# GpSimd's sums of the softmax weights in operations of 512 columns instead of 1,024

### What does this kernel compute?

```python
def _L0_conv_ref(x, qkv_w, proj_w, proj_b):          # 12 heads of 32 channels, N = 32 * 32 = 1024 tokens
    ...
    attn = jnp.einsum('bhnd,bhmd->bhnm', q, k) * SCALE
    attn = jax.nn.softmax(attn, axis=-1)
    out = jnp.einsum('bhnm,bhmd->bhnd', attn, v)
    ...

x = x + _L0_conv_ref(_gn(x), L0_conv_qkv_w, L0_conv_proj_w, L0_conv_proj_b)
x = x + _L1_conv_ref(_gn(x), L1_conv_Wf, L1_conv_bf, L1_conv_Wv, L1_conv_bv, L1_conv_Wp, L1_conv_bp, L1_conv_sim_alpha, L1_conv_sim_beta)
```

### Which lines change?

In every window but the first, each add of GpSimd is split by columns: one operation for the first head of the pair (columns 0 to 511) and one for the second (512 to 1,023). Each waits for the exponentials of its own head. The semaphore `sum_done[p]` is still raised once, by the second operation. VectorE's adds stay whole.

```diff
                 for S in range(SPAN):
                     if S % 8 and win.attends:
                         for p in range(1 if vector_adds(win.kind, S) else 2):
-                            pool.wait_ge(exp_done, win.count(192, 4 * S + 2 * p + 2))
-                            if S % 8 == 1:
-                                if S > 1 or win.second:
-                                    H = (S // 8 - 1) % 6
-                                    pool.wait_ge(work_ready, win.ready(win.number(("den", H))))
-                                so_far = prob[:, (2 * S - 2 + p) % 6, :]
-                            else:
-                                pool.wait_ge(sum_done[p], win.count(42, sums(S - 1)))
-                                so_far = psums[:, p, :]
-                            nc.gpsimd.tensor_tensor(psums[:, p, :], so_far, prob[:, (2 * S + p) % 6, :],
-                                                    ALU.add).then_inc(sum_done[p], 1)
+                            for r in (slice(0, N),) if win.kind == "first" else (slice(0, 512), slice(512, N)):
+                                pool.wait_ge(exp_done, win.count(192, 4 * S + 2 * p + r.stop // 512))
+                                if S % 8 == 1:
+                                    if S > 1 or win.second:
+                                        H = (S // 8 - 1) % 6
+                                        pool.wait_ge(work_ready, win.ready(win.number(("den", H))))
+                                    so_far = prob[:, (2 * S - 2 + p) % 6, r]
+                                else:
+                                    pool.wait_ge(sum_done[p], win.count(42, sums(S - 1)))
+                                    so_far = psums[:, p, r]
+                                ins = nc.gpsimd.tensor_tensor(psums[:, p, r], so_far, prob[:, (2 * S + p) % 6, r], ALU.add)
+                            ins.then_inc(sum_done[p], 1)
```

### What does the profiler show before the change?

One profiled execution on the slowest core, in us unless ns is written; L12 is line 12 of the kernel. 1 busy time (PEld: TensorE's weight loads), 2 busy tenths in 40 slices (PEclk: granted clock), 3 DMA queues, 4 the chain that ended last, 5 costly groups with the idle time before them and its releaser, 6 DMA issues.

```text
span 4730.7 us, 68452 instructions
## 1 busy us (share of the span) xinstructions
PE 4592.4 (97%) x23417; PEld 2567.8 (54%) x23417; DVE 3311.3 (70%) x5753; ACT 2408.2 (51%) x4967; POOL 3478.0 (74%) x1538
## 2 busy tenths in 40 slices
PE   7999999999999999999999999999999999999997
PEld 3455555555555555555555555555555555555544
DVE  5877777676777767676776777677777676766773
ACT  2545455455554555545455554544545555455552
POOL 2877777777777777777777777777777777777771
PEclk9999999999999999999999999999999999999998
DMA  3221121212212121112211212112121221212100
GB/s 113 53 65 43 44 72 37 75 37 60 60 46 61 37 79 46 48 55 51 70 48 41 62 49 68 43 48 68 38 74 37 64 56 46 60 37 74 28 22 26
DMA packets 132265, 252.96 MB, mean 53 GB/s; under 512 B 36944, under 2 KB 41552, under 8 KB 131920
## 3 DMA queue, kind: packets, MB, share of 16 engines
q1 hardware_dynamic: 131920, 248.59, 19.6%
HBM read 70.72 MB, written 25.17 MB: 20 GB/s over the span
## 4 chain that ended last, share of the span: by engine, by line
PE 80%; DVE 15%; issue 3%; ACT 1%; POOL 1%; SPq 0%; DMA 0%; ACTq 0%; POOLq 0%; DVEq 0%
PE bank L507 13%; PE bank L735 13%; PE bank L720 12%; PE bank L514 11%; PE bank L520 6%; PE bank L669 6%; DVE mx L976 6%; PE bank L647 5%; PE bank L675 3%; PE bank L687 2%; PE bank L680 2%; PE bank L625 2%; DVE simm L1141 2%; DVE rden L1161 1%; DVE simm L1143 1%
## 5 line engine op out<-in xcount | busy, mean ns | idle before, releaser
L1278 POOL TENSOR_TENSOR psums<-psums,prob 128x1024 f32<-128x1024 f32 x1134 | 2681.2, 2387 | 358.3 <-ACT prob L893 343.1
L976 DVE TENSOR_REDUCE mx<-bank 128x1 f32<-128x512 f32 x3072 | 1983.1, 675 | 609.5 <-PE bank L507 587.5
L893 ACT ACTIVATE prob<-bank 128x512 f32<-128x512 f32 x3072 | 1620.4, 603 | 500.4 <-PE bank L720 493.7
L507 PE MATMUL bank<-ks,qs 96*128 96x512 f32 x3072 | 1372.2, 448 | 32.7 <-DVE mx L976 17.8
L720 PE MATMUL bank<-qs,ks 98*128 98x512 f32 x3072 | 1364.8, 445 | 7.9 <-ACT prob L893 6.1
L1278 POOL TENSOR_TENSOR psums<-prob 128x1024 f32<-128x1024 f32 x192 | 454.4, 2386 | 729.9 <-PE bank L625 656.8
L735 PE MATMUL bank<-prob,vt 128*32 128x512 f32 x6144 | 823.3, 608 | 0.0
L507 PEld LDWEIGHTS bank<-ks,qs 96*128 96x128 f32 x3072 | 586.8, 191 | 388.7 <-DVE mx L976 128.0
L720 PEld LDWEIGHTS bank<-qs,ks 98*128 98x128 f32 x3072 | 585.8, 191 | 288.2 <-issue 100.3
L514 PE MATMUL bank<-xn,wqkv 128*128 128x512 f32 x1152 | 553.5, 618 | 4.8 <-ACT xn L779 3.9
L514 PEld LDWEIGHTS bank<-xn,wqkv 128*128 128x128 f32 x1152 | 214.2, 194 | 285.5 <-issue 264.6
(11 more groups left out here) (115 smaller groups left out, 3500.4 us busy)
## 6 DMA issues: line engine op xcount, KB each, us to landing
ks<-kst SPq DMA_DIRECT2D x576, 128.0 KB, 2.3
qs<-qst SPq DMA_DIRECT2D x1152, 64.0 KB, 2.0
xc<-x SPq DMA_DIRECT2D x75, 512.0 KB, 3.3
xr<-x SPq DMA_DIRECT2D x96, 256.0 KB, 3.2
y<-xr SPq DMA_DIRECT2D x96, 256.0 KB, 2.3
qs<-nmp SPq DMA_DIRECT2D x192, 8.0 KB, 1.9
wqkv<-qkv_t SPq DMA_DIRECT2D x3, 576.0 KB, 8.5
xr<-x SPq DMA_DIRECT2D x3, 512.0 KB, 4.6
```

What stands on the lines that cost most here:

```text
L507: return mm(out, qs[0:96, half_buf, h, qt * P:qt * P + P], ks[0:96, buf, h, kh * 512:kh * 512 + 512], start=True, stop=True)
L893: nc.scalar.activation(prob[:, (2 * S + h // 2) % 6, (h % 2) * 512:(h % 2) * 512 + 512], score[(4 * S + h) % 3][:, :], ACT.Exp, scale=SCAL ...
L976: return v.tensor_reduce(mx[:, half, i, m % 2:m % 2 + 1], out[:, :], AX.X, ALU.max)
L1278: nc.gpsimd.tensor_tensor(psums[:, p, :], so_far, prob[:, (2 * S + p) % 6, :], ALU.add).then_inc(sum_done[p], 1)
```

### How fast was the old version?

| | |
|---|---|
| time, median of 3 runs | 4736.77 us (4732.87 to 4739.38) |
| the profiled execution | 4732.58 us |
| its span in the profile | 4730.7 us |
| TensorE matmul busy | 4592.4 us (97%) |
| VectorE busy | 3311.3 us (70%) |
| ScalarE busy | 2408.2 us (51%) |
| GpSimd busy | 3478.0 us (74%) |
| chain of waits | TensorE 80%, VectorE 15%, issue 3%, ScalarE 1%, GpSimd 1% |

### What was predicted before the run?

The prediction took TensorE, busy 97% of the span, to bound the kernel. It added 1.7 us and 0.3 us at the last sample's end, 4736.8 + 2 = 4738.8 us, and predicted 4738.5 us, range 4729 to 4752.

### Did it help?

Change in run time: +2.2%.

The changed kernel takes 4838.84 us (median of 6 runs, 4833.23 to 4841.5). The kernel before, timed beside it, takes 4733.51 us (4731.0 to 4739.38). The ratio is 1.0218, with a 95% interval of 1.0205 to 1.0231, so the change costs 105.3 us. The profiled execution of after has a span of 4837.4 us.

A forecast was written before the change was run, and what follows sets the result against it.

The forecast's parts named there:

- The cost of one split add on GpSimd: Outside the first sample, two adds of 512 columns cost 193 ns more than one of 1,024 columns (2,387 ns).
- 241 us: Extra GpSimd time from 1,250 split adds: 84 in each of 14 middle samples and 74 in the last.
- the middle samples neither gain nor lose: In the 14 middle samples, fourteen split adds delay the end by at most 2.7 us, within about 5.9 us spare.
- slack of 5.9 us before the denominators: In a middle sample's tightest group of eight steps, GpSimd idles 6.91 us after its adds; denominators take about 1 us.
- The strongest way to slower: GpSimd and VectorE hold each other up: VectorE loses 76 us, kernel about 4750 us; slower by over 0.2% had 0.15.
- the earlier start of the first half gains nothing: The first half's add need not wait for the second head's exponential, but this gains nothing, as nobody waits.
- The last sample was forecast to lose 2 us: At its end, bound by the adds, nine split adds cost 1.7 us, and the group before 0.3 us.

### Why was the prediction wrong?

It forecast 4738.5 us (its own sum came to 4738.8), next to no change, and gave slower by over 0.2% a chance of 0.15. The kernel got 2.18% slower, 4838.84 us.

The main cause is that VectorE's comparison at line 1141, which has two SBUF inputs, isn't let in while GpSimd runs its short adds back to back. It is one of four VectorE operations that make a mask in the second layer (the mask operations below), four times in a sample, once for each quarter. In the first quarter of each of the 14 middle samples it stands for 8.0 us where it took 1.05 us before, until GpSimd pauses; in the second it takes 3.7 instead of 2.6 us. Three runs show it. With only the 18 of 84 adds around the two longest stalls made whole again, the kernel took 4706.23 us (0.9942 of before). With every add short and GpSimd waiting once in each step for its own last add, so that it pauses, it took 4672.09 us (0.9875), and line 1141 at most 1.2 us. And with nothing but those 18 adds split, it took 4858.85 us (1.0268).

The steps, one by one:

- The cost of one split add on GpSimd was right: 193 ns forecast, 2 x 1287 - 2387 = 187 ns measured. Multiplied up to 241 us it was too high. GpSimd's busy time grew by 170.9 us, as the records of adds that follow each other overlap.
- The step that sank the forecast is that the middle samples neither gain nor lose, as nobody waits for the adds. They grew by 8.0 us each. The step read only waits on semaphores, and by those it held: the denominators still wait 9.1 us. But VectorE waited for GpSimd without a semaphore, inside its own instruction, and no list of waits has that. The row to read was a duration. Line 1141 took 424 ns at the least and 1302 ns on average before, and in 60 of its 64 places it took clearly more than the least: it already waited for GpSimd there.
- The forecast set a slack of 5.9 us before the denominators against a delay of at most 2.7 us. That was the right check for the denominators and the wrong one for the kernel. More GpSimd time also closes its pauses. Around the first quarter's mask GpSimd used to work for 7.20 us, pause for 0.30 us, and start anew 1.6 us before line 1141; after the change it works 17.3 us without a pause.
- The strongest way to slower that it named, GpSimd and VectorE holding each other up, had the right two engines. It was priced at 76 us of VectorE time, of which 15% would count, 4750 us; a hold over several GpSimd operations wasn't in it. Measured, the four mask operations grew by only 306.5 - 269.6 = 36.9 us, and nearly three times as much came out at the end. A share of the chain is an average, and the stall is a lump. In one of them, followed through the trace, TensorE had 3.6 us of work left when it began. Then it stood for 5.2 us, and in the next 7.7 us its granted clock was 0.58 on average, so about 7.7 x 0.42 / 0.5 = 6.5 us of them at 1.2 GHz, which loses 3.2 us of work. 5.2 + 3.2 = 8.4 us, against 8.0 us by which a middle sample grew.
- That the earlier start of the first half gains nothing wasn't tested by itself. But short adds do gain where the hold doesn't strike: with 66 of 84 split the kernel was 0.6% faster than before. VectorE's masks then wait for the rest of a short add, and the four of them took 246.6 instead of 269.6 us. That this shorter wait is the whole gain is argued from the durations, not shown.
- The last sample was forecast to lose 2 us. From its first mask to the end it took 240.6 instead of 246.1 us. Line 1141 takes at most 1.07 us in it and comes early in GpSimd's runs, within the first five operations. That VectorE's own adds there keep the runs short, and where the gain comes from, is not shown.

How the hold begins is shown only in part. In the trace of the changed kernel, I counted the ends of GpSimd operations that fell while one of the four mask operations stood, where the next GpSimd operation followed at once. Counted from GpSimd's last pause or from the last time a mask operation was let in, the first five let it in 97 times and never passed it, and the eighth to sixteenth passed it 112 times and never let it in; no end lay between. In a bare test with 20 adds and one comparison it was let in after one add at every width, even behind twelve adds. With all other engines busy and a semaphore raised by each second add it was shut out again, up to 26.2 us, and also with adds of 1,024 columns. So the width of 512 isn't needed; a long run is, and something beside it. One candidate comes from the change itself: its short adds raise the semaphore only once a pair, where each long add raised it. In the small test no run with a semaphore for every add held the comparison, but no version of the kernel varied this, so it stays open. Whether the long adds of the kernel before could hold VectorE there is open as well. Its mask operations never met a GpSimd operation later than the third of a run. By the Trainium skill, page "SBUF — State Buffer", section "SBUF: two separate sides", the other engine is blocked for the whole instruction. Most cases agree (2474 ns at most in the bare test, one add and the comparison itself); the 8.0 us here and the 26.2 us of the test don't.

### What carries over to other kernels?

When an operation of GpSimd changes, list VectorE's operations with two SBUF inputs beside it and compare their mean duration with their shortest; the difference is waiting that no list of waits shows. Splitting GpSimd's work gave VectorE shorter waits only where GpSimd's runs stayed short: here one wait a step for its own last add turned 2.2% slower into 1.25% faster. And price a stall by its longest piece against the buffers in front of the bounding engine, not by its sum.

### What did the runs show that was not expected?

- GpSimd can keep VectorE out over many of its instructions: 7 operations and 8.0 us in the kernel, 12 adds and 26.2 us in a small test. VectorE's two-input operation then ends 0.28 us after the add that lets it in.
- A pause of about 0.1 us (2497.05 to 2497.13) once a step was enough to end the hold. It even pays in the kernel with long adds: 4717.79 against 4742.83 us.
- An idle stretch of 5.2 us on TensorE was followed by 7.7 us at a granted clock of 0.58, where it had been 1.00 before.
